# Half of Wq in front of the tables, second weight folds directly behind the first, x transposed behind both

**Profile.** One profiled execution on the slowest core, in us unless ns is written; L12 is line 12 of the kernel. 1 busy time (PEld: TensorE's weight loads), 2 busy tenths in 40 slices (PEclk: granted clock), 3 DMA queues, 4 the chain that ended last, 5 costly groups with the idle time before them and its releaser, 6 DMA issues.

```text
span 360.1 us, 6569 instructions
## 1 busy us (share of the span) xinstructions
PE 336.1 (93%) x2092; PEld 199.0 (55%) x2092; DVE 265.7 (74%) x468; ACT 191.5 (53%) x376; POOL 192.4 (53%) x160
## 2 busy tenths in 40 slices
PE   4978999999999989999999999989999998999995
PEld 4955644334335434454434445434336467999995
DVE  0375884599699699678979966988993578564864
ACT  1235555557557466564755854556756542445331
POOL 9200959754985888687498597744454520000000
PEclk9899999999999999999999999999999999999999
DMA  7998519960434507507234341640731600000100
GB/s 196 208 305 296 176 55 216 222 123 21 132 13 15 153 7 23 154 1 24 52 103 16 21 141 6 23 144 8 23 92 4 24 0 3 0 2 2 28 0 25
DMA packets 16298, 27.52 MB, mean 76 GB/s; under 512 B 5126, under 2 KB 11718, under 8 KB 16144
## 3 DMA queue, kind: packets, MB, share of 16 engines
q1 hardware_dynamic: 16272, 27.19, 40.5%
HBM read 17.99 MB, written 0.46 MB: 51 GB/s over the span
## 4 chain that ended last, share of the span: by engine, by line
PE 70%; DVE 17%; issue 5%; DMA 4%; ACT 2%; SPq 1%; DVEq 0%; POOL 0%; ACTq 0%; POOLq 0%
PE bank L1105 18%; PE bank L1235 9%; PE bank L1206 8%; DVE mx_part L731 8%; PE bank L1080 7%; PE bank L1236 7%; PE bank L1220 5%; PE bank L1124 4%; DVE G L757 3%; DMA G<-in_w_exp 2%; PE bank L1046 2%; DMA G<-in_wkr 2%; PE bank L980 1%; PE bank L1114 1%; PE bank L1068 1%
## 5 line engine op out<-in xcount | busy, mean ns | idle before, releaser
L419 POOL TENSOR_TENSOR G<-G 125x448 f32<-125x448 f32 x96 | 121.3, 1287 | 67.1 <-ACT G L614 67.1
L614 ACT ACTIVATE G<-bank 125x448 f32<-125x448 f32 x192 | 100.3, 544 | 79.5 <-PE bank L1236 77.4
L731 DVE TENSOR_REDUCE mx_part<-bank 128x1 f32<-128x500 f32 x168 | 105.5, 669 | 35.7 <-PE bank L1080 35.6
L1105 PE MATMUL bank<-G,V 125*64 125x448 f32 x384 | 82.8, 552 | 0.0
L1235 PE MATMUL bank<-Q_hi,K_both 128*125 128x448 f16 (+1 forms) x192 | 70.7, 368 | 1.7 <-ACT Q_lo L474 1.1
L1236 PE MATMUL bank<-Q_lo,K_hi 128*125 128x448 f16 (+1 forms) x192 | 67.7, 352 | 0.0
L1080 PE MATMUL bank<-K_both,Q_hi 128*128 128x500 f16 x168 | 59.7, 377 | 8.2 <-DVE mx_part L731 7.9
L757 DVE TENSOR_TENSOR G<-G 125x448 f32<-125x448 f32 x64 | 59.4, 949 | 4.7 <-ACT G L614 4.7
L1235 PEld LDWEIGHTS bank<-Q_hi,K_both 128*125 128x125 f16 x192 | 26.0, 135 | 39.1 <-issue 22.8
L1105 PEld LDWEIGHTS bank<-G,V 125*64 125x64 f32 x384 | 23.2, 136 | 35.3 <-issue 21.0
L1206 PE MATMUL bank<-kv,W 128*128 128x224 f16 x384 | 39.3, 259 | 0.0
(11 more groups left out here) (118 smaller groups left out, 354.8 us busy)
## 6 DMA issues: line engine op xcount, KB each, us to landing
G<-in_w_exp SPq DMA_DIRECT2D x8, 768.0 KB, 5.8
V<-roped SPq DMA_DIRECT2D x8, 336.0 KB
W<-in_wq SPq DMA_DIRECT2D x4, 512.0 KB, 14.8
W<-in_wo SPq DMA_DIRECT2D x1, 2048.0 KB, 8.8
kv<-in_ctx SPq DMA_DIRECT2D x1, 1680.0 KB
recip<-recip_row SPq DMA_DIRECT2D x14, 112.0 KB, 7.9
W<-in_kcq SPq DMA_DIRECT2D x2, 768.0 KB, 12.3
K_hi<-K_both SPq DMA_DIRECT2D x8, 187.5 KB, 5.9
```

The lines of the kernel that those rows point to most:

```text
L419: nc.gpsimd.tensor_tensor(to, a, Pr[:, (2 * t + j) % RING, :], ALU.add).then_inc(pool_added, 1)
L614: nc.scalar.activation(Pr[:, k % RING, :], ST[k % 3][0:KP, 0:HALF], ACT.Exp, scale=1.0 / QS)\
L731: nc.vector.tensor_reduce(mx_part[:, r, q:q + 1], MX[(c + i) % 2][:, 0:MXC], X_AXIS, ALU.max).then_inc(mx_read, 1)
L1105: last = nc.tensor.matmul(PV[64 * j:64 * j + 64, 0:HALF], V[c % 2][:, t, :], Pr[:, (2 * t + j) % RING, :], start=(t == 0), stop=(t == KT_N ...
```

**Timings so far.**

| what | value |
|---|---|
| measured, median of 3 runs (lowest, highest) | 360.84 us (358.91, 362.11) |
| profiled execution | 362.45 us, span 360.1 us |
| TensorE, VectorE, ScalarE, GpSimd busy | 336.1, 265.7, 191.5, 192.4 us |
| chain that ended last | TensorE 70%, VectorE 17% of the span |
| fold 1 and 2, second half, TensorE (L989, L994) | 22.34 to 25.03 us |
| transposes of x (L1002) | from 21.42 us, 0.98 us, after 2.18 us idle |
| fold 3, first half (L1018) | from 26.50 us, 1.95 us |
| first transposes of fold 4 (L1027) | from 29.36 us, after 0.91 us idle |
| rope on VectorE (L719 to L722) | 25.27 to 28.17 us |

**Task.**

```python
x = x + xattn(layernorm(x), ctx, Wq, w_kc_q, w_kc_kv, W_qr, W_kr, Wo)   # x (8, 56, 256), ctx (8, 1500, 64)
x = x + ffn(layernorm(x), W1, Wg, W2, Ws1, Wsg, Ws2, gate_w, gate_b, biases)
# in xattn, per head h (16 heads):
q_big   = (x @ Wq.T)[h] @ w_kc_q[h]            # 128 -> 192
q_r     = q_big @ W_qr[h]                      # 192 -> 64
kv_rope = ctx * cos + rotate_half(ctx) * sin   # keys, 64 wide
scores  = q_r @ (kv_rope @ W_kr[h]).T ; attn = softmax(scores)
out     = concat_h((attn @ kv_rope) @ w_kc_kv[h].T) @ Wo.T
```

**Patch.** The two loads of the first half of Wq are issued in front of those of cos, sin and the keys of batch 0 instead of behind them; the second half stays where it was. On TensorE, ScalarE and VectorE the folds 1 and 2 of pairs 4 to 7 come directly behind those of pairs 0 to 3, and the transposes of x and the copies of their results come behind both halves. VectorE still normalises x between the two halves, and ScalarE still takes the square root and loads a table there. The four multiplications by the identity in front of fold 3 are gone; the nine behind the first half stay.

```diff
@@ -264,15 +264,18 @@
             def keys(b):
                 return ctx[b].rearrange("(p t) c -> p (t c)", p=KP)
 
+            def load_wq(half):
+                for j in range(2):
+                    h = PAIRS * j + 4 * half
+                    sp.dma_start(Wq[:, h:h + 4], wq[DK * h:DK * (h + 4)].rearrange("(h k) d -> k h d", k=DK)).then_inc(in_wq[half], 16)
+
+            load_wq(0)
             for i, of in enumerate((cos, sin)):
                 for part in ROW_PARTS:
                     sp.dma_start(cs[part, i, :], of[part]).then_inc(in_cs, 16)
             for part in ROW_PARTS:
                 sp.dma_start(kv[part, 0, :], keys(0)[part]).then_inc(in_kv0, 16)
-            for half, loaded in enumerate(in_wq):
-                for j in range(2):
-                    h = PAIRS * j + 4 * half
-                    sp.dma_start(Wq[:, h:h + 4], wq[DK * h:DK * (h + 4)].rearrange("(h k) d -> k h d", k=DK)).then_inc(loaded, 16)
+            load_wq(1)
             for part in ROW_PARTS:
                 sp.dma_start(kv[part, 1, :], keys(1)[part]).then_inc(in_kv1, 16)
             def copy_v(n, c):
@@ -567,11 +570,11 @@
             act.wait_ge(var_ready, 1)
             nc.scalar.activation(std[:], rstd[:], ACT.Sqrt).then_inc(std_ready, 1)
             nc.scalar.preload_act_table(ACT.Exp)
+            fold_half(HALVES[1])
             for i in (0, 2):
                 act.wait_ge(xt_made, i + 1)
                 copy(xnT[:, :, TP * i:TP * i + TP], banks[i][:, 0:2 * TP].rearrange("p (c n) -> p c n", c=2))\
                     .then_inc(xt_act, 1)
-            fold_half(HALVES[1])
             k_hi(0, 0)
             for half, part in enumerate(HALVES):
                 for s in (3, 4):
@@ -995,15 +998,13 @@
                 if half == 0:
                     folded(0, PAIRS - 1)
                     keep_warm(WARM_UP)
-                    pe.wait_ge(xn_ready, 1)
-                    for i in range(TT):
-                        folded(2, i)
-                        for c in range(2):
-                            last = nc.tensor.transpose(banks[i][:, TP * c:TP * c + TP], xn1[:, i, 128 * c:128 * c + 128],
-                                                       ident[0:TP, 0:TP])
-                        last.then_inc(xt_made, 1)
-            folded(2, PAIRS - 1)
-            keep_warm(WARM_UP // 2)
+            pe.wait_ge(xn_ready, 1)
+            for i in range(TT):
+                folded(2, i)
+                for c in range(2):
+                    last = nc.tensor.transpose(banks[i][:, TP * c:TP * c + TP], xn1[:, i, 128 * c:128 * c + 128],
+                                               ident[0:TP, 0:TP])
+                last.then_inc(xt_made, 1)
 
             def fold3(half):
```

**Predicted.** The prediction took VectorE, through the normalisation of x and rope, to bound the opening. Later keys (0.5 us) plus a clock drop (0.8 us) added 1.3 us to 360.8, giving 362.0 us, 8 times in 10 between 359.0 and 364.5.

**Outcome.** Change in run time: +0.82%.

The changed kernel takes 363.31 us (median of 9 runs, 362.47 to 364.62) against 360.84 us before (median of 9, 358.91 to 362.11). The ratio is 1.0082 with a 95% interval of 1.0056 to 1.0107, so it is slower by about 3 us, within 1% and clear of noise.

What follows compares the result with a forecast made beforehand.

Steps and rivals of the forecast that it cites:

- What bounds the opening: Opening: waits run through VectorE's normalisation of x, then rope; TensorE ending fold 3 near 24.7 instead of 28.4 us gains nothing.
- When the keys land: Load queue in the opening: the last piece of the keys lands at 25.8 us, with the same bytes ahead as before.
- rope starts 0.5 us later than before: VectorE in the opening: rope waits for the keys until 25.8 instead of starting at 25.27 us, costing 0.5 us.
- The clock term: TensorE's idle stretch from 24.7 to about 30 us lowers its clock; half of 1.7 us of work, 0.8 us, is lost.
- The gain that was lost: VectorE comes free at 23.7 us, up to 1.6 us early, but rope's wait for the keys loses that gain.

**Why the time came out in the range, and which terms were wrong.**

The main cause is the order of the loads. Half of Wq, 1 MB, in front of the tables and the first keys makes the rotary embedding of those keys ("rope", on VectorE) wait for the keys; in the two traces of the change it waits 3.9 and 4.7 us and begins at 24.34 and 25.78 us, where the kernel before began it at 22.70 us in its undelayed trace with no wait for a load. With the change of the loads alone the kernel took 363.71 us, 1.05% above before (0.49% to 1.62%); with the loads put back and the new order of the folds kept it took 360.45 us, 0.15% under it (0.45% under to 0.14% above).

**What bounds the opening.** The prediction had the chain run through VectorE and rope, and said that it is of no use if TensorE ends fold 3 (the product with Wq) earlier. That held: fold 3 of the first half began at 20.28 us, against 26.50 and 24.33 us in the two traces of before, and nothing came of it. Fold 4 needs copies of fold 3's result, and these stand behind rope on both engines that make them: in VectorE's program, and in ScalarE's behind a conversion of rope's result, for which ScalarE waited 7.08 us. In eight traces of this kernel and its variants the time from the first chunk of the row maxima to the end was 323.9 to 324.8 us.

**When the keys land.** The prediction put the last piece of the keys at 25.8 us, since the new order has the same bytes in front of it that the second load of Wq had. It landed at 24.24 and 25.68 us in the two traces of the change, and at 25.84 us with TensorE's pause filled with multiplications by the identity. The reasoning by bytes in the queue held, within 1.6 us. The Trainium skill's page "DMA: Bandwidth & Descriptors", section "Queues, rings and completion order", states that each DMA engine takes the descriptors of a ring in order; the trace agrees, as another 1 MB ahead moved rope to 28.75 us.

**The step that failed: "rope starts 0.5 us later than before".** This term was mis-sized. The 25.27 us it was measured from came from one trace in which TensorE's first fold began 2 us late and ran at half clock for 3.4 us. A second trace had rope at 22.70 us, and against that the keys, landing at 24.24 to 25.84 us, come 1.5 to 3.1 us late. Runs sorted by their mean clock give the cost as an estimate. With the new order of the folds in both, runs at a mean clock of 0.988 to 0.991 had a median span of 358.9 us with the loads in the old order and 361.5 us in the new: 2.6 us. Close to full clock, 7 of 26 runs of before (0.998 or more) had a median span of 357.0 us and 4 of 10 runs of the change with the pause filled (0.999 or more) one of 360.4 us: 3.4 us, or about 3.0 if 0.999 is asked of both. By all of these readings the later keys cost 1.5 to 3.4 us, not 0.5.

**The clock term.** The prediction took half of a 1.7 us drop behind TensorE's pause. In the traces of the change the drop is there: the clock falls to half (1.2 GHz) after 4.4 and 3.3 us without a matmul and is low from about 26.6 to 33.5 us. Rope to first chunk takes 12.21 and 11.51 us instead of 10.31, so it costs 1.9 and 1.2 us. In the trace with the pause filled it was 10.32 us again. But as a difference it is small: the kernel before has drops of its own, and its median span of 358.6 us is 1.6 us above the 357.0 us of its runs near full clock. So, by this estimate, the drop mostly moved. With the pause filled the kernel still took 362.64 us, 2.0 us above before by medians on the same chip. The Trainium skill's page "TensorE: Matmul & The Clock Gate", section "What's actually happening", states that the clock is set by how busy TensorE has recently been and that the number of matmuls at the low clock varies between runs of the same kernel; the traces agree, with a low stretch at 10 to 14 us in one trace of before and none in the other.

**The sum.** 0.5 + 0.8 us gave 362.0 us; 363.31 us was measured, 2.5 us above before by medians and 3.0 by the ratio. The direction and the range held, but the split was the wrong way round: the loads carry the loss, and the clock adds little as a difference. That the sum came near is in part luck, as a late draw made the first term too small and the second was too large.

**The gain that was lost.** The prediction had VectorE come free up to 1.6 us early and the gain lost to the keys. VectorE did come free early. With the loads put back it began rope at 20.10 us, 2.6 us before the undelayed trace of before (0.6 us of this because the normalisation of x ended earlier in that trace). There Wq landed at 23.2 us, the clock fell in the wait, and fold 3 took 3.68 instead of 1.95 us, so the first chunk began at 33.30 against 33.01 us. Each order of the loads gives one side its data early and makes the other wait; no run tried an order in between.

**What to carry to other kernels.**

A load that is moved forward in a queue makes the loads behind it wait for its bytes: here another 1 MB ahead of the keys moved rope by 2.97 us. So price the new last arrival against the moment at which its user would be free in an undisturbed run. A start time read from one trace of an opening can itself be late: compare it with a second trace, or with runs at the same clock, before a difference of half a microsecond is built on it. Work that an engine ends earlier is worth nothing while its user stands behind something else in program order, and the pause that it leaves can drop TensorE's clock, which here took 1.2 and 1.9 us in two traces.

**What the runs showed of the hardware that was not expected.**

The clock fell after pauses of quite different length. In one trace of before TensorE had no matmul for 2.1 us ahead of its first fold, and the clock fell about 1.2 us after the matmuls had set in again. In the trace with only the loads changed it fell at the end of a pause of 2.17 us ahead of the transposes of x, and in the second trace of before it held through 2.17 us at the same place. With only the loads changed it then stayed at half for about 10 us, although TensorE was busy 4.76 of the 5 us from 20 to 25 us.

The same loads land at different times. With the changed order of the loads the last piece of the keys landed at 24.24, 24.84, 25.68 and 25.84 us in four traces, a spread of 1.6 us, or over half of the effect that was to be explained.
